# A state-space block, attention and feed-forward network on one core: a pipeline over chunks, spreads by DMA, fp32 attention by row groups and softplus as one ScalarE function

## The edit

The four chunks of 512 positions (two batches, two chunks each) go through one pipeline instead of two turns of a loop. Time is counted in slots, one pair of scan tiles each; the stages of a chunk (`pre`: norm, projections, softplus; `head`: output projection, norm, q, k, v; `attend`; `tail`: feed-forward network, MLP, norms) are generators whose steps every engine takes up at given slots (`PRE_AT` and the others). All 16 pairs of a chunk come before the next chunk's; the last state is kept in `carry_sb`. delta, delta times x, B and C are written to memory and read back spread over the partitions. Scores are fp32 products of 32 rows (one head in each row group of TensorE) instead of stacked bf16 parts; the sums of probabilities come from columns of ones in `vt_sb`. silu is ScalarE's function instead of a tanh and products, and delta its softplus function. All four taps of the convolution are matmuls for both halves, and the skip with `D_skip` is a matmul too.

```diff
-                def abs_exp(c):
-                    act.wait_ge(S["dtraw_ready"], count("dtraw_ready", c + 1))
-                    for h in range(NH):
-                        last = nc.scalar.activation(l_sb[:, c, h, :], bank(XPROJ_BANK[c] + 1), ACT.Abs,
-                                                    scale=W("dtw", h, h + 1), bias=W("dtb", h, h + 1))
-                    last.then_inc(S["abs_ready"], 1)
-                    act.wait_ge(S["abs_ready"], count("abs_ready", c + 1))
-                    nc.scalar.activation(e_sb[:, c, :, :], l_sb[:, c, :, :], ACT.Exp,
-                                         scale=-1.0).then_inc(S["expabs_ready"], 1)
...
-                def round_u(c):
-                    dve.wait_ge(S["expabs_ready"], count("expabs_ready", c + 1))
-                    nc.vector.tensor_scalar(u_sb[:, c, :, :], e_sb[:, c, :, :], 1.0, None,
-                                            ALU.add).then_inc(S["u_ready"], 1)
-                def residue(c):
-                    dve.wait_ge(S["u_ready"], count("u_ready", c + 1))
-                    nc.vector.scalar_tensor_tensor(out=u_sb[:, c, :, :], in0=u_sb[:, c, :, :], scalar=-1.0,
-                                                   in1=e_sb[:, c, :, :], op0=ALU.add,
-                                                   op1=ALU.subtract).then_inc(S["resid_ready"], 1)
-                def relu_log(c):
-                    dve.wait_ge(S["dtpre_ready"], count("dtpre_ready", 2 * c + 2))
-                    dve.wait_ge(S["log1p_ready"], count("log1p_ready", c + 1))
-                    nc.vector.scalar_tensor_tensor(out=delta_sb[:, c, :, :], in0=dt_sb[:, c, :, :], scalar=0.0,
-                                                   in1=l_sb[:, c, :, :], op0=ALU.max,
-                                                   op1=ALU.add).then_inc(S["relulog_ready"], 1)
...
-                def spread(q, k, src, ready):
-                    pr, c, _, _ = scan_tile(8 * q)
-                    for s in range(2):
-                        h, j = (2 * pr + s) // 4, (2 * pr + s) % 4
-                        last = mm(bank(k + s), C("selD")[:, 128 * j:128 * j + 128], src[:, c, h, :], start=True,
-                                  stop=True)
-                    last.then_inc(S[ready], 1)
...
+NEVER = 10 ** 6
+SLOTS = 106
+PRE_AT = {1: 2.5, 2: 22.5, 3: 38.5}
+HEAD_AT = {0: 18, 1: 34, 2: 50, 3: 66}
+ATT_AT = {0: 23, 1: 39, 2: 60, 3: 74}
+TAIL_AT = {0: 43.5, 1: 59.75, 2: 74, 3: 95}
...
+            def bounce_delta(k):
+                sp.wait_ge(S["delta_ready"], 2 * k + 2)
+                sp.dma_start(delta_dram[k].rearrange("(h p) t -> p h t", h=NH), delta_sb[:, :, :]).then_inc(delta_bounced, 16)
...
+            def every_group(rows, first, step):
+                return bass.AP(rows.tensor, rows.offset + first * CT, [[step * CT, NS], [0 if step else CT, DS], [1, CT]])
...
+            def load_delta(k, pr):
+                U = 4 * k + pr
+                sp.wait_ge(delta_bounced, 16 * (k + 1))
+                if U >= NREP:
+                    sp.wait_ge(S["decay_ready"], 8 * (U - NREP + 1))
+                for e in range(2):
+                    sp.dma_start(drep_sb[:, U % NREP, e, :],
+                                 every_group(delta_dram[k], DS * (2 * pr + e), 0)).then_inc(drep_loaded[U % NREP], 16)
...
+                act.preload_act_table_set("softplus")
+                act.wait_ge(S["dtraw_ready"], k + 1)
+                if k:
+                    act.wait_ge(delta_bounced, 16 * k)
+                    act.wait_ge(S["du_ready"], k)
+                for h in range(NH):
+                    nc.scalar.activation(delta_sb[:, h, :], bank(P0), ACT.Softplus, scale=W("dtw", h, h + 1),
+                                         bias=W("dtb", h, h + 1)).then_inc(S["delta_ready"], 1)
...
+            def drive(P):
+                k, pr, ng = pair_at(P)
+                U = P // 4
+                if P % 4 == 0:
+                    dve.wait_ge(durep_loaded[U % NREP], 32 * (U // NREP + 1))
+                if pr == 0:
+                    dve.wait_ge(brep_loaded[ng], 16 * (k + 1))
+                if P:
+                    dve.wait_ge(S["state_ready"], 2 * P)
+                nc.vector.tensor_tensor(banks(DRIVE, 2), durep_sb[:, U % NREP, :, :], twice(brep_sb[:, ng, :]),
+                                        ALU.mult).then_inc(S["drive_ready"], 1)
...
+            def hc(P):
+                k, pr, ng = pair_at(P)
+                pool.wait_ge(S["state_ready"], 2 * P + 2)
+                if pr == 0:
+                    pool.wait_ge(crep_loaded[ng], 16 * (k + 1))
+                if P >= NHC // 2:
+                    pool.wait_ge(S["hc_summed"], 2 * P - NHC + 2)
+                st, slot = 2 * P % NST, 2 * P % NHC
+                nc.gpsimd.tensor_tensor(hc_sb[:, slot:slot + 2, :], state_sb[:, st:st + 2, :],
+                                        twice(crep_sb[:, ng, :]), ALU.mult).then_inc(S["hc_ready"], 1)
+                if k % NC == 0:
+                    p = P % PAIRS
+                    nc.gpsimd.tensor_copy(carry_sb[:, 2 * p:2 * p + 2],
+                                          state_sb[:, st:st + 2, CT - 1]).then_inc(S["carry_ready"], 1)
...
+            def attend(k):
...
+                n, before = key_tiles(k), units_before(k)
+                for u in range(2 * n):
+                    yield t + 1.25 + u / 2
+                    _, _, q0 = score_unit(k, u)
+                    act.wait_ge(S["scores_ready"], before + u + 1)
+                    if before + u >= NPT:
+                        act.wait_ge(S["pv_ready"], before + u + 1 - NPT)
+                    nc.scalar.activation(pt_sb[:, (before + u) % NPT, :, q0:CT], banks(S0, 2)[:, :, q0:CT],
                                          ACT.Exp).then_inc(S["probs_ready"], 1)
...
+            def attend(k):
+                pe_q = qk_sb[:, k % NQK, 0, :]
+                for m in range(n):
+                    yield t if m < 3 else t + 1 + (m - 3) / 4
+                    i, h, diagonal, K = max_unit(k, m)
+                    rows = slice(32 * h, 32 * h + 32)
+                    if m == 0:
+                        pe.wait_ge(S["qk_stored"], k + 1)
+                        if k:
+                            pe.wait_ge(S["h2_ready"], k)
+                    if m >= 3:
+                        pe.wait_ge(S["max_ready"], before + m - 2)
+                    kk = (k if diagonal else k - 1) % NQK
+                    b = MAX_BANK[m % 3]
+                    last = mm(bank(b, 0, K), pe_q[rows, 128 * i:128 * i + 128], qk_sb[rows, kk, 1, 0:K], start=True,
+                              stop=not diagonal)
+                    if diagonal:
+                        last = mm(bank(b, K - 128, K), identb[:, :], maskb[:, :], start=False, stop=True)
+                    last.then_inc(S["max_scores"], 1)
+                t += n // 4 + 1
+                yield t + 0.5
...
+                def scores_t(u):
+                    g, j, q0 = score_unit(k, u)
+                    kk = (k - c + j // 4) % NQK
+                    if u == 0:
+                        pe.wait_ge(S["maxrows_stored"], k + 1)
+                    else:
+                        pe.wait_ge(S["probs_ready"], before + u)
+                    for e in range(2):
+                        h = 2 * g + e
+                        rows = slice(32 * h, 32 * h + 32)
+                        mm(bank(S0 + e, q0, CT), qk_sb[rows, kk, 1, 128 * (j % 4):128 * (j % 4) + 128], pe_q[rows, q0:CT],
+                           start=True, stop=False)
+                    for e in range(2):
+                        h = 2 * g + e
+                        rows = slice(32 * h, 32 * h + 32)
+                        last = mm(bank(S0 + e, q0, CT), onesb[rows, :], maxrow_sb[rows, q0:CT], start=False,
+                                  stop=(j < 4 * c))
+                    if j >= 4 * c:
+                        for e in range(2):
+                            last = mm(bank(S0 + e, q0, q0 + 128), maskb[:, :], identb[:, :], start=False, stop=True)
+                    last.then_inc(S["scores_ready"], 1)
+                def weighted(u):
+                    g, j, q0 = score_unit(k, u)
+                    kk = (k - c + j // 4) % NQK
+                    pe.wait_ge(S["probs_ready"], before + u + 1)
+                    if u == 0:
+                        pe.wait_ge(S["v_stored"], k + 1)
+                    if g and j == 0:
+                        pe.wait_ge(S["attn_ready"], 2 * k + 1)
+                    for e in range(2):
+                        last = mm(bank(V, q0, CT, rows=slice(64 * e, 64 * e + 64)), vt_sb[:, kk, j % 4, g, :],
+                                  pt_sb[:, (before + u) % NPT, e, q0:CT], start=(j == 0), stop=(j == nt - 1))
+                    last.then_inc(S["pv_ready"], 1)
...
+                for u in range(2 * nt):
+                    yield t + 1 + u / 2
+                    scores_t(u)
+                    if u >= 2:
+                        weighted(u - 2)
...
```

(85 more changed lines are left out.)

1554 lines of the change are left out of this document (549 added, 1005 removed).

## The computation

```python
def step(h, inp):                                   # 1024 steps, 256 channels x 16 states
    x_t, d_t, B_t, C_t = inp
    dA = jnp.exp(d_t[:, :, None] * A)
    h = dA * h + d_t[:, :, None] * B_t[:, None, :] * x_t[:, :, None]
    return (h, jnp.sum(h * C_t[:, None, :], axis=-1))
# mamba_block
xn = rmsnorm(x, norm_m_w)
x_ssm, z = jnp.split(xn @ in_proj_w.T, 2, axis=-1)
x_ssm = silu(depthwise_causal_conv(x_ssm, conv_w, 4 taps) + conv_b)
Bp, Cp, dt_raw = split(x_ssm @ x_proj_w.T, [16, 32])
delta = jax.nn.softplus(dt_raw @ dt_w.T + dt_b)
y = (selective_scan(x_ssm, delta, -jnp.exp(A_log), Bp, Cp, D_skip)) * silu(z)
h = x + y @ out_proj_w.T
# attention_block, L = 1024
attn = softmax(where(causal, -inf, q @ k.T * head_dim ** -0.5))
h = h + (attn @ v) @ o_w.T
h = h + (silu(rmsnorm(h) @ gate_w.T) * (rmsnorm(h) @ up_w.T)) @ down_w.T
# around it
x = _layernorm(x + h)
x = _layernorm(x + gelu(x @ w1 + b1) @ w2 + b2)
```

## The kernel as it stood

| | |
|---|---|
| time, median of 3 runs | 625.44 us (623.15 to 628.15) |
| profiled execution, its own time | 624.57 us |
| its span in the trace | 622.8 us |
| PE busy | 448.3 us (72%) |
| DVE busy | 467.2 us (75%) |
| ACT busy | 280.6 us (45%) |
| POOL busy | 182.0 us (29%) |
| mean granted TensorE clock | 0.871 of full speed |
| DMA | 5.89 MB, 9 GB/s over the span |

### One profiled run, no edit

How to read it: one execution, slowest core, us unless ns; L and a number is a source line. 1 busy time by engine, 2 the same in 40 slices (tenths; PEclk the granted TensorE clock), 3 DMA queues, 4 the chain that set the end, 5 groups by cost and what they waited for, 6 DMA issues and landing times. The chain is left out here.

```text
span 622.8 us, 5898 instructions
## 1 busy us (share of the span) xinstructions
PE 448.3 (72%) x1770; PEld 164.2 (26%) x1780; DVE 467.2 (75%) x506; ACT 280.6 (45%) x431; POOL 182.0 (29%) x98
## 2 busy tenths in 40 slices
PE   4876476566656878988978566756566668989886
PEld 1321111111111244333543111111111123433335
DVE  5799868898895567666178997998888747866624
ACT  4665523223313533764728643323232145466573
POOL 3034555455543100000100454555455411000010
PEclk9976978677868889999999887878876789999998
DMA  5000000000000000000010000000000000000010
GB/s 217 0 1 1 1 0 1 1 0 1 0 0 1 1 0 2 2 0 15 20 38 0 1 0 1 0 0 1 0 1 0 1 1 1 1 1 2 1 35 34
DMA packets 1763, 5.89 MB, mean 9 GB/s; under 512 B 320, under 2 KB 320, under 8 KB 1600
## 3 DMA queue, kind: packets, MB, share of 16 engines
q1 hardware_dynamic: 1728, 5.47, 2.4%
HBM read 4.42 MB, written 1.05 MB: 9 GB/s over the span
## 5 line engine op out<-in xcount | busy, mean ns | idle before, releaser
L305 POOL TENSOR_TENSOR hc_sb<-state_sb,crep_sb 128x1024 f32<-128x1024 f32 x64 | 152.5, 2384 | 136.8 <-DVE state_sb L758 111.1
L436 ACT ACTIVATE decay_sb<-ps,nega_sb 128x512 f32<-128x512 f32 x128 | 85.1, 687 | 158.0 <-DVE state_sb L758 111.3
L1081 PE MATMUL ps<-hc_sb,c_sb 128*32 128x512 f32 x256 | 81.9, 740 | 45.6 <-POOL hc_sb L305 33.8
L721 DVE TENSOR_TENSOR ps<-ps,brep_sb 128x1024 f32<-128x1024 f32 x56 | 68.9, 1230 | 26.1 <-PE ps L1011 24.9
L758 DVE TENSOR_TENSOR_SCAN state_sb<-decay_sb,state_sb,ps 128x512 f32<-128x512 f32 x64 | 78.7, 1268 | 1.1
L1011 PE MATMUL ps<-delta_sb,c_sb 128*128 128x512 f32 x64 | 44.0, 824 | 31.4 <-ACT decay_sb L436 27.8
L1011 PE MATMUL ps<-du_sb,c_sb 128*128 128x512 f32 x64 | 48.9, 906 | 23.2 <-DVE ps L721 23.2
L815 DVE TENSOR_REDUCE negmax_sb<-ps 128x1 f32<-128x128 f32 (+7 forms) x64 | 45.8, 752 | 19.4 <-PE ps L1113 19.0
L758 DVE TENSOR_TENSOR_SCAN state_sb<-decay_sb,ps 128x512 f32<-128x512 f32 x48 | 56.0, 1207 | 0.8
L494 ACT ACTIVATE brep_sb<-ps 128x512 f32<-128x512 f32 (+3 forms) x96 | 41.4, 494 | 29.8 <-PE ps L1150 26.7
L316 POOL TENSOR_TENSOR delta_sb<-delta_sb,b_sb 128x512 f32<-128x512 f32 x4 | 4.2, 1038 | 164.1 <-DVE delta_sb L887 164.1
(11 more groups left out here) (160 smaller groups left out, 719.3 us busy)
## 6 DMA issues: line engine op xcount, KB each, us to landing
x_sb<-x SPq DMA_DIRECT2D x3, 512.0 KB, 3.7
w_sb<-wts SPq DMA_DIRECT2D x1, 1365.0 KB, 8.6
out<-decay_sb SPq DMA_DIRECT2D x4, 256.0 KB, 2.2
c_sb<-cst SPq DMA_DIRECT2D x1, 593.0 KB, 5.7
decay_sb<-convw SPq DMA_DIRECT2D x1, 512.0 KB, 6.8
w_sb<-wts SPq DMA_DIRECT2D x1, 314.5 KB, 6.0
b_sb<-b SPq DMA_DIRECT2D x1, 0.5 KB, 6.1
```

Of the source, the lines that this page charges most:

```text
L305: nc.gpsimd.tensor_tensor(hc_sb[:, slot:slot + 2, :], state_sb[:, st:st + 2, :], twice(crep_sb[:, c, ng, :]), ALU.mult).then_inc(S["hc_rea ...
L436: nc.scalar.activation(decay_sb[:, i % NDEC, :], bank(s), ACT.Exp, scale=nega_sb[:, col:col + 1]).then_inc(S["decay_ready"], 1)
L721: nc.vector.tensor_tensor(drive_at(k), banks(DU_BANK, 2), twice(brep_sb[:, c, ng, :]), ALU.mult).then_inc(S["drive_ready"], 1)
L1081: mm(bank(4 + c, rows=slice(32 * j, 32 * j + 32)), C("sum"), hc_sb[:, i % NHC, :], start=(ng == 0), stop=(ng == NG - 1)).then_inc(S["hc_su ...
```

## Measured

Run time went up by 12.8%.

The changed kernel took 706.82 us (median of 4 runs, 701.18 to 710.83) against 626.8 us for the kernel before on the same chip (623.15 to 628.54): ratio 1.128, 95% interval 1.118 to 1.137. It is slower.

What follows compares the result with a forecast made beforehand. The prediction took the scans to be bound by VectorE and TensorE, both in order and waiting for each other. It summed 45 us to the first scan, 335 us of scans and 142 us behind them to 522 us, range 475 to 580.

Steps and rivals of the forecast that it cites:

- 45 us to the first scan: From the start to the first scan, trips through memory included: 45 us.
- in return the scores are fp32: Attention on TensorE: a full fp32 matmul has two records of about 0.6 us, 1.2 us together.
- The step under the scans: Scan stage: VectorE 234 us plus some 60, TensorE 310 us; with in-order waits, 335 us rather than 300.
- The step behind the scans: After the last pair of scans: remaining attention, maxima, score units, output projection and last tail, 142 us.
- the rest of chunk 2's attention: Behind the last pair of scans: what remains of that chunk's attention, 29 us.
- the maxima of chunk 3: Behind the last pair of scans: that chunk's maxima, 30 us, and rows of maxima, 5 us.
- The 16 units of scores: Behind the scans: score, exponential and product one behind the other, 2.5 us per unit, 40 us.
- Output projection and last tail: At the end of the kernel: 8 us for the output projection and 30 us for the last tail.
- The loads: Spreads read back from memory, about 24 MB: 142 us at 169 GB/s, so not alone enough for a slower kernel.
- VectorE's price of a pair: In the scans: a product of 1.231 us and two scans of 1.207 us, 3.65 us; 64 pairs make 234 us.
- The way to a slower kernel that the prediction named: In the scans: spreads and in-order TensorE waits hold every slot at 7 us, not 5.2; 635 us in all.
- Its chance of 0.07: Whole kernel: the chance given to the changed kernel being slower, against 0.90 for faster by over 1%.

## Looking back

### Why the prediction was wrong

The prediction was 522 us, faster; measured were 706.8 us against 626.8. It summed 45 us to the first scan, 335 us of scans and 142 us behind them; the trace has 56, 416 and 227 us. Taken away one after the other, the fp32 attention was worth 73 us, the later loads 30 us and the longer drive 29 us, which gives 574.8 us. The 53 us that are left are a first scan at 56.5 instead of 45 us and 181 instead of 142 us behind the scans.

**The main cause is the fp32 attention on TensorE.** Maxima, scores and weighted sums in fp32 keep TensorE busy for 191 us, where the kernel before needed 113 us and 14 us more for building its stacks of bf16 parts. With q, k, values and probabilities in bf16 and nothing else changed the three are 71 us and the kernel took 634.0 us: 73 of the 80 us that the change lost. 46 us of it lie behind the scans and 23 us under them, by the traces. The prediction named this cost ("in return the scores are fp32") and counted its matmuls; the steps that failed are the two that turned busy time into length.

**The step under the scans.** "TensorE, by counting its matmuls, 310 us in the same 64 slots" was right: the trace has 307 us of TensorE and 310 us of VectorE. "I take 335 us rather than 300" was not: two engines at 74% each made 416 us. TensorE's sums stand in its queue behind attention products and projections, GpSimd waits for them (92.5 us), and with that the scans' buffers; VectorE's maxima wait for TensorE in turn. Taken away in this order, the fp32 attention shortened the stage by 23 us, the later loads by 26 and the longer drive by 32 us: the 335 us had put loads and drive at nothing, and together they weigh more here than the attention. With bf16 attention, no later loads and the drive read from PSUM the stage took just 335 us, but with 249 us of TensorE and 273 us of VectorE in it, so the match with the forecast is luck.

**The step behind the scans.** 142 us were forecast, 227 measured. The 142 us left out that the rest of chunk 1's tail, the tail of chunk 2 and the projections of chunk 3 are still to come at the last scan and share the one in-order TensorE: the rest of chunk 2's attention with them took 55 us instead of 29 (475 to 530 us), the maxima of chunk 3, interleaved with a tail, 60 us with their rows instead of 35. The 16 units of scores took 60 us instead of 40, because a unit of score, exponential and weighted sum is 4.34 us and not 2.5. "2.5 us" fits the full clock: where the trace has it, a pair of scores takes 1.13 us, the product with the row maxima 0.38 and the exponential 1.02, 2.5 us together. Output projection and last tail took 49 us instead of 38. With bf16 attention the stretch was 181 us, still above 142; that the tails and the dependent steps make up these 39 us is argued, not shown.

**The loads.** The prediction's reason against a slower kernel was that the spreads need 142 us at 169 GB/s. That rate came from large plain loads; the spreads ran at 98 GB/s, 2.6 us for 256 KB. It was still right that they are not the cause: without the later ones the kernel took 700.1 us instead of 706.8, which is hardly clear of the noise. But they hide behind the first cause. Once the attention was bf16, leaving them out gave 29.8 us, and sending the same bytes in parts of 64 KB gave 38.6 us, 8 us of them before the first scan.

**VectorE's price of a pair.** 3.65 us was taken from a drive that read one operand from PSUM; the change put both into SBUF. The mean of the drive went from 1.23 to 1.79 us. With the fp32 attention that cost nothing (709.1 us in one run with the drive read from PSUM); with bf16 attention and without the later loads it was worth 29.4 us.

**What was right.** Most of the attention did move under the scans, VectorE has 111 us less to do, and the softplus chain and TensorE's spreads are gone. Softplus as one function was not taken apart by a run, but in the trace both halves of delta take 1.45 us and the two table loads around them 1.28 us each, once for each of four chunks, too little for any of the terms above. The way to a slower kernel that the prediction named, a TensorE in order that holds every slot at 7 us, was close: the slots were 6.5 us. With the forecast's other terms that gives 603 us, still faster; the 85 us behind the scans, where that way changed nothing, made the kernel slower. Its chance of 0.07 was too low: the terms for both stages assumed little waiting, and their errors went the same way.

### What to carry to other kernels

Where two streams of work share an engine that works in order, add the busy times of all engines, but don't take the larger as the length: here 307 and 310 us made 416. Before work is moved under another stage, price it in the form it will have there: fp32 products of 32 rows cost as much as full ones when they ran one at a time, and at the low clock also side by side; and what is left behind the last stage adds its whole length. When taking one suspect away changes nothing, take it away again once the first limit is gone: loads and drive were worth 7 and 0 us with fp32 attention; with bf16 attention the loads were worth 30 us and, once they were gone, the drive 29 us.

### What the runs showed of the hardware

**Products of few rows and the clock.** A maximum of 32 rows took as long a record as one of 128 rows (median 587 and 590 ns). The Trainium skill, page "TensorE: Matmul & The Clock Gate", section "Why this matters for your kernels", says that a single product with K of 32 takes the time of one with K of 128 and that the gain lies in several running at once; the trace agrees. Two heads' scores did run side by side, and at a granted clock of 1.00 the pair took 1.13 us. But the last stretch of such products ran at 0.50 with TensorE busy 94% of it, and at 0.97 with 128 rows, so that there the pair took 2.08 us one way and 1.98 us the other. Why it fell there with products of 32 rows is not shown. With bf16 operands the clock behind the scans rose only from 0.70 to 0.75 with 128 rows.

**VectorE and GpSimd exclude each other.** With two operands in SBUF the drive waits for GpSimd's product or makes it wait. GpSimd's lines of the kernel after, beside VectorE's:

```profile
106.78 3.38 POOL L362 TENSOR_TENSOR hc_sb<-state_sb,crep_sb 128x1024 f32<-128x1024 f32 x1 [0.17 <-DVE state_sb L646]
```

```profile
106.74 1.23 DVE L626 TENSOR_TENSOR ps<-durep_sb,brep_sb 128x1024 f32<-128x1024 f32 x1
```

The drive began 0.04 us earlier and ran its 1.23 us; GpSimd's product took 3.38 us instead of 2.35. Where GpSimd was first, as at 120.10 us, its product took 2.35 us and the drive, begun 0.02 us later, 3.41 us. With one operand in PSUM neither happened (none of 63 drives over 1.23 us, none of 64 products over 2.37 us). The Trainium skill, page "SBUF — State Buffer", section "SBUF: two separate sides", says that VectorE with two SBUF inputs and a GpSimd operation reading SBUF share one pair of ports under an exclusive lock for the whole instruction; the trace agrees.

**The form of a transfer.** The source of a spread had an outermost dimension of 4, and the DMA engines' share was 0.26 of all 16, at 98 GB/s. The same bytes with an outermost dimension of 32, in 64 KB parts, ran at 141 GB/s, with a share of 0.53 from 60 to 74 us. Size and outermost dimension changed together, so no run tells the two apart. The Trainium skill, page "DMA: Bandwidth & Descriptors", section "Rules for kernel authors", says that an outermost dimension smaller than 16 confines a transfer to at most that many engines; by that rule the spreads had 4 of 16, and the share of about a quarter agrees. What then held the parts to about half of the engines is not shown.
